# Expert layer of an attention and soft-mixture block: fp32r products replaced by products of scaled fp16 parts

## The chip, the cores and the metric

The kernel runs on one core of a Trainium2 chip. The metric is the device time of one execution in microseconds; lower is better. The kernel before took 1164.14 us (median of 3 runs, 1162.72 to 1166.11).

## What is computed

Two layers, both with a residual. `B, N, S, D = 16, 100, 361, 256`: 16 batches of 100 tokens, 256 wide.

```python
x = x + xattn(_layernorm(x), ctx, ctx, mask, ...)
# second layer; h is the doubly normalised x (norm_g, norm_b), 16 experts e, 64 slots s each
se = _layernorm(slot_embeds, slot_g, slot_b) * scale
logits = einsum('bnd,esd->bnes', h, se)
dispatch = softmax(logits, axis=1)                      # over tokens
combine = softmax(logits.reshape(b, n, -1), axis=-1)    # over all slots
slots = einsum('bnd,bnes->besd', h, dispatch)
gate = gelu(einsum('besd,edf->besf', slots, Wg) + bg)
up = einsum('besd,edf->besf', slots, Wu) + bu
eout = einsum('besf,efo->beso', gate * up, Wd) + bd     # f = 512, o = 256
x = x + einsum('bns,bso->bno', combine, eout)
```

## The kernel before

There are three phases, each a block of its own with one instruction stream per engine; a block ends when all of its engines have ended.

**Attention** (`attention_phase`) runs over the batches in a software pipeline. It writes `x1`, the residual, and prepares the slot embeddings. Its probabilities are already two fp16 parts.

**Routing** (`routing_phase`) is a pipeline over the batches with steps t = -2 to 17. Steps 3 to 11 are a hardware loop; the others are written out. In one step ACT copies the logits (`l_sb`), the first half of `combT`, then the normalised tokens of the next batch (L1108, signalling `xn_kept`), then more. GpSimd (POOL) multiplies the dispatch weights by their reciprocal sums (`disp_n`, L964) and then takes two inverse square roots (L973, L980), each of which VectorE (DVE) waits for in the middle of the two layernorms (L1033, L1041). Combine and dispatch weights go to DRAM. In steps 15 and 16 the first slots are already made (`first_slots`), in two rounds of four batches each, with a high and a low part (`first_slots_hi` on ACT, `first_slots_lo` on DVE). The parts of the weights of experts 0 and 1 are made by `weights_hi` and `weights_lo`: for expert 0 in step 1, for expert 1 at the end.

**Experts** (`expert_phase`) goes over 8 pairs of experts. A pair has two halves h (8 batches each) and in each half two experts e. One (h, e) is called a unit here, so there are 32 units. ROWS = 512 rows (8 batches by 64 slots) go through one unit:

- four steps c of 128 hidden columns. For each, TensorE (PE) makes gate and up with six 512-column matmuls each (L1539): the high part of the weights with the high and the low part of the slots, and the low part of the weights with the high part. ACT makes the gelu (L1486), DVE multiplies by up (L1430), ACT makes the high part of the product (`hid_h`, L1490), DVE the low part (`hid_l`, L1435). There are two PSUM banks each for gate and up, so gate of c waits for the product of c-2.
- after c = 0 and 2, PE makes a round of the next half's slots (`slots`, L1512: four 128-column matmuls from fp32 operands, which the trace shows as eight), ACT and DVE split them (L1473, L1406); after c = 1 and 3 a round of `combine` of the previous half (L1519, fp32) and DVE adds it (`combine_add`, L1415).
- then the down product, 48 matmuls of 256 columns (L1579), three for each of 4 row tiles t and 4 chunks c, in this order:

```python
DOWN_ORDER = [(0, range(FC - 1)), (2, range(FC - 1)), (0, [FC - 1]), (2, [FC - 1]), (1, range(FC)), (3, range(FC))]
```

So the first 18 matmuls need `hid_h` and `hid_l` of c = 0 to 2 only and the 19th needs those of c = 3. `down_done` is raised after the 36th and after the 48th, and DVE adds the bias each time (`eo`, L1453). In h = 0 the parts of `wd` are made during c = 1 (ACT, L1496) and c = 2 (DVE, L1441). The parts of the next pair's gate and up weights are made at the end of the unit of the same expert in h = 1: expert 0's after (1, 0), expert 1's after (1, 1) (L1274 on ACT, L1279 on DVE, after the second `eo`). PE waits for `wl_ready[e]` before the unit of expert e.

All high and low parts of this phase are fp32r (4 bytes). POOL issues the loads of weights, `disp` and `comb`; SP moves `eo` into `eo_pair`. Every engine goes through its stream in order, so an instruction waits behind everything written ahead of it.

## Time and profile before

| | us |
|---|---|
| median of 3 runs | 1164.14 |
| the profiled execution | 1163.88 |
| its span, first to last instruction | 1162.2 |
| attention, until about | 355 |
| routing, until about | 501 |
| experts, until the end | 661 |

The profiled execution is the one that the trace describes; its time is 1.7 us above its span, and 0.3 us below the median. "PE" is TensorE's matmuls and "PEld" its weight loads. The engine lines of the profile give busy time, share of the span and instruction count. In a timeline each row is a start, a duration, the engine, the line and the tiles out<-in, and in brackets the engine's idle time before it and what ended it. A matmul's duration includes its way through the array, so the pace of a stream is read from starts, not from durations.

### The profile page before, as it was taken

What the parts mean: (1) busy time and instruction counts of PE and PEld (TensorE: products, weight loads), DVE (VectorE), ACT (ScalarE), POOL (GpSimd) and SP (SyncE); (2) the same over time, 40 slices, a digit from 0 to 9 for tenths busy, and PEclk for the clock granted to TensorE, in tenths of its full rate; (3) what the DMA queues carried; (4) which work ended last, traced back from release to release, by engine and by line L of the source; (5) the groups of instructions that cost most, each with busy time, mean ns of one, the idle gap of its engine ahead of it and who ended that gap; (6) DMA issues with size and microseconds to landing.
All of it is one profiled execution on the core that took longest, in us unless ns stands there. A gap on an engine that the chain in (4) does not pass through costs nothing.

```text
span 1162.2 us, 22171 instructions
## 1 busy us (share of the span) xinstructions
PE 1063.1 (91%) x7172; PEld 869.9 (75%) x7172; DVE 698.5 (60%) x1247; ACT 576.3 (50%) x1084; POOL 332.6 (29%) x348
## 2 busy tenths in 40 slices
PE   5688999999877888789999999999999999999997
PEld 3466777777663444478888888888888888888885
DVE  5556777777636888544555555655645555556544
ACT  2376878778655788733433343433424334333421
POOL 5267767667664343210010010100100100100000
PEclk8789999999958999889999999999999999999998
DMA  8858778678403534432142242432331331422123
GB/s 208 183 120 142 168 156 159 155 140 172 88 2 96 145 99 112 122 129 65 41 132 75 56 117 74 107 103 76 113 92 41 113 93 41 131 74 54 47 57 83
DMA packets 115080, 121.50 MB, mean 105 GB/s; under 512 B 46633, under 2 KB 105445, under 8 KB 115029
## 3 DMA queue, kind: packets, MB, share of 16 engines
q1 hardware_dynamic: 100908, 79.07, 30.5%
q0 software_dynamic: 10960, 40.67, 11.5%
q10 hardware_dynamic: 3160, 1.11, 0.6%
q8 instruction: 28, 0.46, 0.2%
q14 instruction: 24, 0.19, 0.1%
HBM read 73.87 MB, written 29.93 MB: 89 GB/s over the span
## 4 chain that ended last, share of the span: by engine, by line
PE 55%; DVE 1%; issue 1%; ACT 0%; DVEq 0%; ACTq 0%
PE down L1579 16%; PE gate L1539 15%; PE up L1539 15%; PE mix L1519 5%; PE mix L1512 4%; DVE gate_sb L1430 0%; ACT hid_h L1490 0%; DVE hid_l L1435 0%; DVE wd_l L1441 0%; DVE x L1415 0%; ACT gate_sb L1486 0%; DVE slot_l L1406 0%; DVEq L1633 0%; DVEq L1429 0%; DVEq L1412 0%
## 5 line engine op out<-in xcount | busy, mean ns | idle before, releaser
L1486 ACT ACTIVATE gate_sb<-gate,bgu 128x512 f32<-128x512 f32 x128 | 88.1, 689 | 222.3 <-PE gate L1539 207.7
L402 POOL TENSOR_TENSOR p_l<-p_f,p_h 121x800 f16<-121x800 f32 (+1 forms) x96 | 163.7, 1718 | 80.4 <-ACT p_h L652 79.5
L1490 ACT ACTIVATE hid_h<-gate_sb 128x512 fp32r<-128x512 f32 x128 | 80.9, 632 | 178.0 <-DVE gate_sb L1430 178.0
L1430 DVE SCALAR_TENSOR_TENSOR gate_sb<-up,bgu,gate_sb 128x512 f32<-128x512 f32 x128 | 95.9, 749 | 103.1 <-PE up L1539 101.3
L486 DVE TENSOR_REDUCE head_max<-at_rows 100x2 f32<-100x722 f32 x124 | 112.9, 910 | 71.8 <-PE at_rows L730 69.8
L1579 PE MATMUL down<-wd_h,hid_h 128*128 128x256 f32 x512 | 150.7, 294 | 0.7 <-DVE hid_l L1435 0.7
L1435 DVE TENSOR_TENSOR hid_l<-gate_sb,hid_h 128x512 fp32r<-128x512 f32 x128 | 88.6, 692 | 93.6 <-ACT hid_h L1490 93.6
L1579 PE MATMUL down<-wd_l,hid_h 128*128 128x256 f32 x512 | 144.8, 283 | 0.0
L1579 PE MATMUL down<-wd_h,hid_l 128*128 128x256 f32 x512 | 144.8, 283 | 0.0
L1263 POOL DMA_DIRECT2D wd<-in_Wd x16 | 12.2, 766 | 320.8 <-DVE eo L1453 300.4
L1579 PEld LDWEIGHTS down<-wd_h,hid_h 128*128 128x128 f32 x512 | 98.0, 191 | 3.4 <-issue 1.0
L1453 DVE TENSOR_TENSOR eo<-down,bd 128x512 f32<-128x512 f32 x64 | 44.3, 692 | 93.3 <-PE down L1579 93.3
L1579 PEld LDWEIGHTS down<-wd_l,hid_h 128*128 128x128 f32 x512 | 98.2, 192 | 0.8
L1579 PEld LDWEIGHTS down<-wd_h,hid_l 128*128 128x128 f32 x512 | 98.1, 192 | 0.0
L647 ACT ACTIVATE p_f<-at_cols 121x800 f32<-121x800 f32 (+1 forms) x96 | 79.7, 830 | 30.4 <-PE at_cols L742 29.4
L1539 PE MATMUL gate<-slot_h,wgu_h 128*128 128x512 f32 x256 | 91.0, 436 | 4.0 <-PEq L1631 4.0
L730 PE MATMUL at_rows<-kt,qt 100*100 100x362 f32 x248 | 74.5, 383 | 12.2 <-DVE head_max L486 11.4
L652 ACT ACTIVATE p_h<-p_f 121x800 f16<-121x800 f32 (+1 forms) x96 | 83.6, 871 | 3.0
L1539 PE MATMUL gate<-slot_l,wgu_h 128*128 128x512 f32 x256 | 80.7, 397 | 0.0
L1539 PE MATMUL up<-slot_l,wgu_h 128*128 128x512 f32 x256 | 80.1, 394 | 0.0
L742 PE MATMUL at_cols<-qt,kt 104*121 104x200 f32 (+1 forms) x384 | 67.8, 303 | 13.4 <-DMA qt<-max_p 8.8
L1539 PE MATMUL up<-slot_h,wgu_h 128*128 128x512 f32 x256 | 80.0, 394 | 0.0
(165 smaller groups left out, 2279.1 us busy)
## 6 DMA issues: line engine op xcount, KB each, us to landing
eo_pair<-eo SPq DMA_DIRECT2D x128, 128.0 KB, 2.4
k_parts<-kq_n SPq DMA_DIRECT2D x16, 724.0 KB, 3.7
kt<-k_parts SPq DMA_DIRECT2D x32, 362.0 KB
wgu<-in_Wg POOLq DMA_DIRECT2D x16, 512.0 KB, 6.2
wgu<-in_Wu POOLq DMA_DIRECT2D x16, 512.0 KB, 6.9
wd<-in_Wd POOLq DMA_DIRECT2D x16, 512.0 KB, 5.2
combine<-combT SPq DMA_DIRECT2D x16, 400.0 KB, 4.0
dispatch<-dispT SPq DMA_DIRECT2D x16, 400.0 KB
```

Of the source, the lines that this page charges most:

```text
L402: nc.gpsimd.tensor_tensor(p_l[i][0:kn, :, 0:N], p_f[i][0:kn], p_h[i][0:kn, :, 0:N], ALU.subtract).then_inc(p_low, 1)
L486: nc.vector.tensor_reduce(head_max[:, :, r], bank[0:N, :, 0:S], AX.X, ALU.max).then_inc(max_ready, 1)
L647: nc.scalar.activation(p_f[u][0:kn].rearrange("k (g e) n -> k g (e n)", g=2), cols_ps[0:kn, :, 0:4 * N], ACT.Exp, scale=1.0 / SCALE_INV).t ...
L652: nc.scalar.activation(p_h[u][0:kn, :, 0:N], p_f[u][0:kn], ACT.Copy).then_inc(p_hi, 1)
L730: mm = nc.tensor.matmul(bank[0:N, c, 0:SW], q[0:ROWS_A, r, N * c:N * c + N], k[0:ROWS_A, r, :], start=True, stop=True)
L742: mm = nc.tensor.matmul(cols_ps[0:kn, e // 2, (e % 2) * 2 * N:(e % 2 + 1) * 2 * N], kt[t % NBUF][0:ROWS_B, r, j * KC:j * KC + kn], qt[t % ...
L1430: nc.vector.scalar_tensor_tensor(gate[c % 2][:], up_ps[c % 2][:], bu_col(bgu, pair, e, c), gate[c % 2][:], ALU.add, ALU.mult).then_inc(hid ...
L1435: nc.vector.tensor_tensor(hid_l[:, c, :], gate[c % 2][:], hid_h[:, c, :].bitcast(F32), ALU.subtract).then_inc(hidl_ready, 1)
L1486: nc.scalar.activation(gate[c % 2][:], gate_ps[c % 2][:], ACT.Gelu, bias=bg_col(bgu, pair, e, c)).then_inc(gelu_ready, 1)
L1490: nc.scalar.activation(hid_h[:, c, :], gate[c % 2][:], ACT.Copy).then_inc(hidh_ready, 1)
L1539: mm = nc.tensor.matmul(bank[:], wt[e][:, kc, i, c * P:(c + 1) * P], st[h][:, kc, e, :, :].rearrange("p b s -> p (b s)"), start=(k == 0), ...
L1579: mm = nc.tensor.matmul(down_ps[t // 2][:, t % 2, :], ht[:, c, t * P:(t + 1) * P], wt[:, c, :], start=(c == 0 and k == 0), stop=(c == FC - ...
```

## The change

1. The parts of the gate/up weights, down weights, slots and hidden values become fp16 instead of fp32r. As fp16 has a small range of exponents, each is scaled by a power of two that is computed from the data: maxima of each expert's weights on DVE (`max_gate_up`, 128x2048 elements each; `max_down`, 128x1024 each; `max_hidden_bias`), shared between partitions through DRAM by SP (`share_maxima`), and 14 small DVE instructions in a chain with eight points at which one waits for the previous (`expert_scales`). They sit: gate/up maxima in the down part of unit (0, 1), down maxima in that of (1, 0), `share_maxima` after it, `expert_scales` behind c = 2 of unit (1, 1); for the first pair in routing steps 1, 2, 12, 13 and 14.
2. Because the scales come that late, the parts of both experts' next gate/up weights are made at the end of unit (1, 1): on ACT both after the last `hid_h`, on DVE expert 0's after the first `eo` and expert 1's after the second.
3. The fp32 slot product becomes three fp16 products. The tokens are kept as `xn_h` (ACT, in place of the fp32 copy) and `xn_l` (POOL, a new 100x256 subtraction at the head of POOL's routing step, behind a wait for ACT's copy). The dispatch weights are loaded into a stage and split by POOL (`slot_weights_parts`: two copies and two subtractions of 100x512 for each half).
4. Subtractions that make a low part become scaled subtractions (one fused instruction each, as many elements). `wd` is loaded earlier, its bias apart. Norm gain and bias are scaled once at the end of attention. Several semaphores are merged. The numbers of units, steps and rounds, and the combine product, are as before.

The diff, cut to its core:

```diff
 routing_phase, POOL
+            if logit:
+                pool.wait_ge(xn_kept, n + 1)
+                nc.gpsimd.tensor_tensor(at_mid(xn_l, n), xn[:], at_mid(xn_h, n), ALU.subtract).then_inc(xn_low, 1)
             if weights:
...
+            if t == B - 2:
+                pool.wait_ge(keep["disp_first"][0], 16)
+                slot_weights_parts(nc, pool, keep, 0, 0)
 routing_phase, DVE
-            if t == 1:
+            if t in (1, 2):
+                max_gate_up(nc, dve, keep, t - 1, 0)
+            if t == B - 4:
+                for e in range(2):
+                    max_down(nc, dve, keep, e, 0)
+                max_hidden_bias(nc, dve, keep, 0)
+            if t == B - 2:
+                expert_scales(nc, dve, keep, 0)
+            if t == B - 1:
                 weights_lo(nc, dve, keep, 0, 0)
 routing_phase, ACT, step 15 (expert 0's was in step 1)
+                if t == B - 1:
+                    weights_hi(nc, act, keep, 0, 0)
                 nc.scalar.activation(l_sb[:], logits[0:N, :, :]...
+def slot_weights_parts(nc, pool, keep, h, hs):
+    for q in range(2):
+        bs = slice(BH * h + 4 * q, BH * h + 4 * q + 4)
+        nc.gpsimd.tensor_copy(keep["disp_h"][:, bs], keep["disp"][:, bs]).then_inc(keep["disp_parts"], 1)
+        pool.wait_ge(keep["disp_parts"], 4 * hs + 2 * q + 1)
+        nc.gpsimd.tensor_tensor(keep["disp_l"][:, bs], keep["disp"][:, bs], keep["disp_h"][:, bs], ALU.subtract)...
+def share_maxima(eng, keep, pair):
+    eng.wait_ge(keep["max_ready"], MAXIMA * pair + MAXIMA)
+    eng.dma_start(flat..., keep["maxima"][:]...).then_inc(keep["max_moved"], 16)
+    eng.wait_ge(keep["max_moved"], 32 * pair + 16)
+    eng.dma_start(keep["all_maxima"][:], flat.partition_broadcast(P)).then_inc(keep["max_moved"], 16)
+def expert_scales(nc, dve, keep, pair):
+    dve.wait_ge(keep["max_moved"], 32 * pair + 32)
+    nc.vector.tensor_reduce(top[:, 0:3, :]..., keep["all_maxima"][:].rearrange("q (p j) -> q j p", p=P), AX.X, ALU.max)
+    done(1)
...
 weights_hi / weights_lo
+    act.wait_ge(keep["scale_step"], SCALE_STEPS * pair + SCALE_STEPS)
+    nc.scalar.activation(keep["wgu_h"][e][:], keep["wgu"][e][:], ACT.Copy, scale=keep["w_scale"][...])
-    nc.vector.tensor_tensor(keep["wgu_l"][e][:], keep["wgu"][e][:], keep["wgu_h"][e][:].bitcast(F32), ALU.subtract)
+    nc.vector.scalar_tensor_tensor(keep["wgu_l"][e][:], keep["wgu"][e][:], w_scale, keep["wgu_h"][e][:], ALU.mult, ALU.subtract)
 expert_phase, tiles
-    wd_h = [sb(f"wd_h{e}", [P, FC, D], F32R) for e in range(2)]
+    wd_h = [sb(f"wd_h{e}", [P, FC, D], F16) for e in range(2)]
-    hid_h, hid_l = sb("hid_h", [P, FC, ROWS], F32R), sb("hid_l", [P, FC, ROWS], F32R)
+    hid_h, hid_l = sb("hid_h", [P, FC, ROWS], F16), sb("hid_l", [P, FC, ROWS], F16)
 expert_phase, DVE
+                        if h == 1 and e == 1 and c == 2 and not last:
+                            expert_scales(nc, dve, keep, pair + 1)
                     for g in range(2):
+                        if h == 0 and e == 1 and not last:
+                            max_gate_up(nc, dve, keep, g, pair + 1)
+                        if h == 1 and e == 0 and not last:
+                            max_down(nc, dve, keep, g, pair + 1)
                         dve.wait_ge(down_done, 2 * u + g + 1)
...
-                    if h == 1 and not last:
-                        weights_lo(nc, dve, keep, e, pair + 1)
+                        if h == 1 and e == 1 and not last:
+                            weights_lo(nc, dve, keep, g, pair + 1)
 expert_phase, ACT
-                    if h == 1 and not last:
-                        act.wait_ge(up_done, FC * u + FC)
-                        weights_hi(nc, act, keep, e, pair + 1)
+                    if h == 1 and e == 1 and not last:
+                        for x in range(2):
+                            act.wait_ge(up_done, FC * (u - 1 + x) + FC)
+                            weights_hi(nc, act, keep, x, pair + 1)
 expert_phase, PE
-                mm = nc.tensor.matmul(mix_ps[...], xn_all[:, b, m * P:(m + 1) * P], disp[:, b, :], start=True, stop=True)
+                for k, (xt, wt) in enumerate((("xn_h", "disp_h"), ("xn_h", "disp_l"), ("xn_l", "disp_h"))):
+                    mm = nc.tensor.matmul(mix_ps[...], keep[xt][:, b, ...], keep[wt][:, b, :], start=(k == 0), stop=(k == 2))
...
+                            if r < 2:
+                                pe.wait_ge(keep["disp_parts"], 4 * (hs + 1) + 2 * r + 2)
```

## Rows read from the trace of the kernel before

**Rows 1.** Profile page: engine totals, granted clock by slice, chain that ended last.

```profile
PE 1063.1 (91%) x7172; PEld 869.9 (75%) x7172; DVE 698.5 (60%) x1247; ACT 576.3 (50%) x1084; POOL 332.6 (29%) x348
...
PEclk8789999999958999889999999999999999999998
...
PE 55%; DVE 1%; issue 1%; ACT 0%; DVEq 0%; ACTq 0%
```

**Rows 2.** Timeline of PE over one unit of the expert phase.

```profile
699.59 0.47 PE L1579 MATMUL down<-wd_h,hid_h 128*128 128x256 f32 x1
699.89 0.28 PE L1579 MATMUL down<-wd_l,hid_h 128*128 128x256 f32 x1
...
705.53 0.63 PE L1539 MATMUL gate<-slot_h,wgu_h 128*128 128x512 f32 x2
...
708.28 1.05 PE L1512 MATMUL mix<-disp,xn 100*128 100x128 f32 x8
709.09 0.70 PE L1539 MATMUL gate<-slot_h,wgu_h 128*128 128x512 f32 x2
...
719.92 0.47 PE L1579 MATMUL down<-wd_h,hid_h 128*128 128x256 f32 x1
```

**Rows 3.** Timeline of PE in attention: first and last of 16 matmuls, 49 columns, fp16 stationary.

```profile
204.46 0.19 PE L762 MATMUL at_out<-v,p_h 121*128 121x49 bf16 x1
...
204.84 0.18 PE L762 MATMUL at_out<-v,p_l 121*128 121x49 bf16 x1
```

**Rows 4.** Timelines of PE, POOL, ACT and DVE in one step of the routing loop.

```profile
432.97 0.56 PE L1138 MATMUL rt_out<-ident,e_comb 100*128 100x100 f32 x4 [1.27 <-DVE dispT L1018]
...
440.63 0.56 PE L1138 MATMUL rt_out<-ident,e_comb 100*128 100x100 f32 x4 [1.26 <-DVE dispT L1018]
```

```profile
433.85 1.52 POOL L964 TENSOR_TENSOR disp_n<-e_disp,rz_slot 128x800 f32<-128x800 f32 x1 [2.91 <-DVE rz_slot L1012]
...
435.73 0.57 POOL L973 TENSOR_TENSOR rt_rs<-rt_ve,neg_half 100x1 f32<-100x1 f32 x1 [0.16 <-POOL rt_ve L969]
```

```profile
434.05 0.41 ACT L1108 ACTIVATE xn<-rt_nx 100x256 f32 x1
```

```profile
434.07 0.18 DVE L1030 BATCH_NORM_AGGREGATE rt_mv<-rt_st 100x2 f32<-100x6 f32 x1 [0.15 <-DVE rt_st L1027]
...
436.33 0.41 DVE L1033 TENSOR_SCALAR rt_y<-x,rt_mv,rt_rs 100x256 f32 x1 [0.33 <-POOL rt_rs L973]
```

**Rows 5.** Groups of instructions by line and shape: busy, mean ns | idle before.

```profile
L1002 DVE TENSOR_REDUCE neg_max<-l_sb 100x1 f32<-100x1024 f32 x16 | 19.4, 1214 | 1.3 <-ACT l_sb L1075 1.3
...
L383 POOL TENSOR_TENSOR v<-v_r,v 119x256 bf16<-119x256 f32 x16 | 10.7, 668 | 3.2 <-ACT v L638 3.2
...
L1279 DVE TENSOR_TENSOR wgu_l<-wgu,wgu_h 128x2048 fp32r<-128x2048 f32 x16 | 36.5, 2282 | 0.5 <-ACT wgu_h L1274 0.5
...
L1274 ACT ACTIVATE wgu_h<-wgu 128x2048 fp32r<-128x2048 f32 x16 | 30.5, 1907 | 0.0
```

**Rows 6.** Timelines of DVE and ACT at the end of routing, steps 14 and 15.

```profile
481.61 1.29 DVE L1018 COPY dispT<-rt_out 100x512 f32<-100x512 f32 x2 [3.31 <-PE rt_out L1152]
```

```profile
481.37 1.07 ACT L1075 ACTIVATE l_sb<-rt_logits 100x1024 f32<-100x1024 f32 x1
```

**Rows 7.** Timeline of DVE at c = 2 of a unit (1, 1).

```profile
736.10 0.75 DVE L1430 SCALAR_TENSOR_TENSOR gate_sb<-up,bgu,gate_sb 128x512 f32<-128x512 f32 x1 [0.71 <-PE up L1539]
737.55 0.69 DVE L1435 TENSOR_TENSOR hid_l<-gate_sb,hid_h 128x512 fp32r<-128x512 f32 x1 [0.70 <-ACT hid_h L1490]
738.16 0.68 DVE L1406 TENSOR_TENSOR slot_l<-mix,slot_h 128x512 fp32r<-128x512 f32 x1
```

**Rows 8.** Timeline of PE: two stretches that follow an idle time.

```profile
468.21 6.12 PE L1167 MATMUL rt_logits<-seT,rt_xnT 128*100 128x512 f32 x8 [2.94 <-ACT rt_xnT L1112]
...
477.46 3.68 PE L1167 MATMUL rt_logits<-seT,rt_xnT 128*100 128x512 f32 x8
...
501.37 1.19 PE L1539 MATMUL gate<-slot_h,wgu_h 128*128 128x512 f32 x2 [4.03 <-PEq L1631]
```

More of the change, by code:

```diff
@@ L940, in step @@
             weights, exps, logit, norm = stages(t)
+            if t == B - 3:
+                share_maxima(sp, keep, 0)
             if t == B - 4:
@@ L1269, in load_hidden_bias, with max_gate_up @@
     eng.dma_start(keep["bgu"][:, 1], a["bu"]).then_inc(keep["bias_in"], 16)
+def max_gate_up(nc, dve, keep, e, pair):
+    dve.wait_ge(keep["wgu_in"][e], 32 * pair + 32)
+    if not (isinstance(pair, int) and pair == 0):
+        dve.wait_ge(keep["max_moved"], 32 * pair)
+    dve.sem_inc(keep["waited"], 1)
+    nc.vector.tensor_reduce(keep["maxima"][:, 0, e:e + 1], keep["wgu"][e][:].rearrange("p c i f -> p (c i f)"), AX.X, ALU.max,
+                            apply_absolute_value=True).then_inc(keep["max_ready"], 1)
@@ L1389, in step @@
             if not last:
+                pool.wait_ge(wdl_ready[1], pair + 1)
+                pool.sem_inc(waited, 1)
+                load_down(pool, a, keep, 1, pair + 1)
+                load_slot_weights(pair + 1, 1, 4 * (2 * pair + 2))
                 for e in range(2):
@@ L1392, in step @@
                     pool.sem_inc(waited, 1)
-                    load_down(pool, a, keep, e, pair + 1)
+                    load_down_bias(pool, a, keep, e, pair + 1)
         pairs(pool, step)
```

286 lines of the change are left out of this document (202 added, 84 removed).

## The prediction, made before the changed kernel ran

> **What bounds the kernel now.** I read the page first [rows 1]. The reader is to see PE at 91% of the span, the granted clock at full speed from the 19th slice on, and a last chain that is PE for 55% of the span: the expert phase, 661 us, is one stream of matmuls. Routing is another kind of stage: its clock digits waver and, as the timelines show, no engine is full there, but a ring of short waits runs through PE, ACT, POOL and DVE. So a PE gain counts in full in the experts, and a few hundred ns in the ring count in routing.
>
> Then I read PE's timeline over one unit [rows 2]. It runs from 699.59 to 719.92, 20.33 us. From starts: the 47 down matmuls after the first take 5.64 us, 120 ns each; the 12 gate/up matmuls of one c take 2.75 us, 229 ns each; a round of slots takes 0.81 us and lengthens the gate behind it (0.70 against 0.63 us) by 0.07. 
>
> **TensorE's gain.** Sixteen attention matmuls of 49 columns with an fp16 stationary operand follow each other in 0.38 us / 15 = 25.3 ns, weight load included [rows 3]; 49 columns are 20.4 ns, so the rest is 4.9 ns. With that, 512, 256 and 128 columns cost 218, 112 and 58 ns. Per unit: 48 x 11 = 0.53 us in gate/up, 48 x 8.4 = 0.40 in down, and a round of slots goes from 0.81 + 0.07 to 12 x 0.058 = 0.70, twice 0.19 = 0.38. The combine stays. Sum 1.3 us, x 32 units = **-43 us**. Bounds: at the bare column rate 0.76 + 0.64 + 0.5 = 1.9, -61 us; if the 13 to 16 ns stay, as nothing here shows fp16 at these widths, only the slots, -12 us.
>
> The Trainium skill, "TensorE: Matmul & The Clock Gate", section "Back-to-back issue gap", gives N/2.4 + 2.5 ns for such matmuls; no run here shows it for fp16. By it the term would be -52 us and the forecast 9 us lower.
>
> **Routing: a subtraction in the ring.** In the steady step POOL begins `disp_n` at 433.85, ends its first root at 436.30, and DVE, which had waited for it, goes on at 436.33 [rows 4]. The new `xn_l` stands ahead of `disp_n` and waits for ACT's copy of the tokens, which ends at 434.46. It costs 0.67 us by the like 256-element subtraction [rows 5], so it ends at about 435.28 with 0.15 us for the wait, and all of POOL's step shifts by 1.43 us. DVE's L1033 has no slack there, and DVE's `dispT` copies, PE's next `combT` and ACT's next token copy come after it in the ring, so the period, 7.66 us from one `combT` to the next, grows to 9.1. About 14 steps: **+20 us**. Bounds: 0 if ACT's copy came earlier (its row speaks against that), 1.9 us a step = 27 if each handover is slow.
>
> **Routing: maxima, scales, weights.** A 1024-element maximum is 1.21 us and a 2048 one would be 2.28 [rows 5]. In steps 1 and 2, 4.6 us of maxima replace the 2.28 us `weights_lo` of step 1, but DVE has now 1.4 us more idle time per step: 0 net. Step 12 gets 2.5 us of maxima, 1.3 visible. The scales of step 14 (4.4 us, next part but one) begin at 478.3, where DVE has 3.3 us idle, and end at 482.7; ACT then makes the 1.9 us high weights before it copies the logits, which begins at 484.6 instead of 481.4 [rows 5, 6]: +3.2. The token copies, gain and bias scaling at the end of attention lie in waits of several us and cost 0. At the start of the experts PE must also wait for a copy and a subtraction of 512 elements on POOL, about 1 us each by twice 256 elements: +1.7. Together **+6 us** (3 to 12).
>
> **Experts: the chain of scales.** DVE at c = 2 of a unit (1, 1) [rows 7]: product at 736.10 = s, low part s + 1.45, slots s + 2.06 for 0.61, free at s + 2.7. Now the scales come: the 768-element maximum 0.95 us, then 13 small instructions. A small dependent one is 0.18 us after a gap of 0.15 [rows 4]; eight such steps are 2.7, the other five at about 0.1 are 0.5, first waits 0.3: 4.4 us. So c = 3, which would start at s + 3.3, starts at s + 7.1 and its low part is ready 2.25 us later, s + 9.35. PE wants it for the 19th down matmul: up of c = 2 ended at s - 0.2, then slots 0.7, gate/up 2.62, combine 0.83, 18 x 0.111: s + 5.95. **PE stalls 3.4 us.** Bounds for the chain 2.2 us (a small instruction every 0.1) to 6 (each with another 0.1 for its computed address): stall 1.2 to 5.
>
> **The clock.** In the trace an idle time of 2.94 us is followed by 8 matmuls in 6.12 instead of 3.68 us [rows 8], and one of 4.03 by a pair in 1.19 instead of 0.63 [rows 2, 8]: the granted level fell from 2.4 to 1.2 GHz. I expect that after 3.4 us: +2.5 us.
>
> **The parts of expert 0.** ACT begins them only after c = 3's high part, and ends at R + 1.2 if R is PE's restart; DVE must first do `eo` after 18 more matmuls. At the low level that is R + 3.8, and with 0.7 + 2.34 (L1279, fused) us R + 7.0, while PE is through its 30 matmuls at R + 5.9: stall 1.1 us (at full clock 1.9 us). Before, this work was done a unit earlier and cost nothing. A pair boundary so costs 3.4 + 2.5 + 1.1 = 7.0 us, 7 of them: **+49 us** (at full clock 5.3 each, 37).
>
> **Experts, small.** In h = 0 the `wd` part stands ahead of c = 3 on DVE (1024 elements, 1.2 us as the maximum of as many [rows 5]), and PE arrives 0.5 us earlier: 0.2 us in 16 units, **+3**. The maxima lie in DVE's wait for down; the first `eo` comes 1 us late, which its move has 3 us to absorb. SP's `share_maxima` needs two DMAs before c = 2, 9 us after it begins; nothing but the next unit's `eo` moves is queued behind it. POOL's splits (4 us) fall into the next unit's first steps and are wanted 20 us later. The wait on `disp_parts` should be met. If that cover were gone, each would stall PE by its own few us.
>
> **Sum.** 1163.9 - 43 + 20 + 6 + 49 + 3 = **1199 us** (the profiled execution is 0.3 below the median). The chance of this case, at 1190 to 1208, is 0.48.
>
> **Rivals.**
> *The clock holds* (0.22): idle times of 1.3 us in routing don't lower it [rows 4]. The boundary is 5.3 us: 1187.
> *The ring loses the clock too* (0.15): PE's gap per routing step grows from 1.3 to 2.7 us, near the 2.94 that was enough [rows 4, 8]. The logits, 3.7 us, would take 2.4 more, of which some 1 us is not covered, in 14 steps: 1213.
> *The scales hide* (0.13), the case on the other side. Place: DVE behind c = 2 of unit (1, 1). If small instructions overlap, PE doesn't stall there, the clock stays, and only expert 0's parts cost, 1.9 x 7 = 13: 1163, and 1145 at the bare column rate. It decides from 2.0 us per boundary, (43 - 29) / 7. Against it: the 0.15 us gap of dependent instructions [rows 4]; for it: DVE is 40% idle.
> *Matmuls overlap* (0.02): if fp16 matmuls overlapped in time as the fp32r ones seem to by their durations, gate/up would no longer hold the unit, and DVE and ACT's chain of 2.8 us per c would: about 16 us a unit, 1163.9 - 32 x 4 + 78 = 1114. Against: 49 columns keep the column rate [rows 3].
> The Trainium skill, same page and section, states about 131 ns per 512-column matmul in a sustained stream, which would make this rival true; no row here has such a pace, and 229 ns stands beside it.
>
> **The numbers.** About 0.3% (3.5 us) is what a measurement here can tell. Faster: most of *scales hide* and *overlap*, 0.12. Same: the edge of *scales hide* and of *clock holds*, 0.06. Slower: 0.82. The range takes in the forecast, the clock cases and their bounds, 1172 to 1215.
>
> **What would show it.** Gate/up starts 218 ns and down starts 112 ns apart. Routing period 9.1 us with DVE's L1033 waiting for POOL some 1.8 us. In each unit (1, 1) a PE idle time of 3.4 us ended by `hid_l` of c = 3, down matmuls at twice their spacing, then an idle time of 1 us ended by `wgu_l`. I am wrong if POOL's shift is absorbed in the ring, if the chain of scales is far from 4.4 us, or if fp16 matmuls don't gain.

## The result, and the profile after

The changed kernel takes **1220.87 us** (median of 4 runs, 1219.49 to 1224.61) against 1164.39 of the kernel before beside it: ratio 1.049, interval 1.0462 to 1.0518. Slower, as forecast, but by 56 us instead of 35, and outside the range of 1172 to 1215. The profiled execution is the slowest of the four, 1224.61 us with a span of 1222.9, so its trace shows 3.7 us more than the median.

The lines of the profile page that answer to [rows 1]:

```profile
PE 1040.0 (85%) x7428; PEld 689.5 (56%) x7428; DVE 795.7 (65%) x1409; ACT 600.7 (49%) x1084; POOL 402.4 (33%) x429
...
PEclk8889999999769898779999999999899899999999
...
PE 36%; DVE 10%; issue 5%; ACT 3%; DVEq 1%; DMA 0%; ACTq 0%; POOL 0%; POOLq 0%
```

PE's busy time fell by 23 us, so it did get faster; VectorE's (DVE) rose by 97 us, and in the last chain PE's share fell from 55% to 36% and DVE's rose from 1% to 10%. By phase, from the timelines:

| | before | after | difference | predicted |
|---|---|---|---|---|
| attention, until | 355.4 | 359.3 | +3.9 | 0 |
| routing, length | 146.0 | 173.8 | +27.8 | +24 |
| experts, length | 660.8 | 689.9 | +29.1 | +10.7 |

(The prediction's +1.7 at the start of the experts is counted with the experts.) Then I cut the expert phase into units. Each entry is the time from the first gate matmul to the first down matmul, and from there to the next unit's first gate; a middle pair is shown, or the span over the seven boundaries.

| unit | before | after | without any wait |
|---|---|---|---|
| (0, 0), (0, 1) | 14.39 + 5.94 | 13.55 + 6.08 | 13.44 + 5.24 |
| (1, 0) | 14.39 + 5.94 | 13.4 to 14.3 + 5.24 | 13.44 + 5.24 |
| (1, 1) | 14.38 + 5.94 | 13.44 + 13.2 to 14.3 | 13.44 + 5.24 |

So a unit is 1.65 us shorter where nothing waits (1.1 in the last two, which make no slots), 52 us over 32 units. All of that and 29 us more is lost: 60 us in the down part of unit (1, 1), 15 in h = 0, 3 in (1, 0), and 2 more in the first two units. PE at a boundary between pairs, from its timeline (start, duration, in brackets the idle time before and what ended it):

```profile
778.06 0.27 PE L1777 MATMUL down<-wd_h,hid_h 128*128 128x256 f16 x1
778.17 0.27 PE L1777 MATMUL down<-wd_l,hid_h 128*128 128x256 f16 x1
...
784.87 0.37 PE L1777 MATMUL down<-wd_h,hid_h 128*128 128x256 f16 x1 [4.68 <-DVE hid_l L1617]
...
791.78 0.59 PE L1740 MATMUL gate<-slot_h,wgu_h 128*128 128x512 f16 x2 [2.15 <-DVE wgu_l L1439]
```

And DVE behind c = 2 of that unit, which answers to [rows 7]; the chain of scales runs from 777.05 to 782.32:

```profile
776.45 0.68 DVE L1588 TENSOR_TENSOR slot_l<-mix,slot_h 128x512 f16<-128x512 f32 x1
777.05 1.52 DVE L1400 TENSOR_REDUCE top<-all_maxima 128x6 f32<-128x768 f32 x1
778.74 0.17 DVE L1403 TENSOR_SCALAR top<-top 128x4 f32<-128x4 f32 x1 [0.16 <-DVE top L1400]
779.06 0.16 DVE L1405 TENSOR_TENSOR top<-top,exponent 128x4 int32<-128x4 int32 x1 [0.15 <-DVE top L1403]
...
782.13 0.16 DVE L1426 SCALAR_TENSOR_TENSOR un_down<-top 128x2 f32 x1
782.32 0.75 DVE L1612 SCALAR_TENSOR_TENSOR gate_sb<-up,bu_s,gate_sb 128x512 f32<-128x512 f32 x1
783.98 0.75 DVE L1617 SCALAR_TENSOR_TENSOR hid_l<-gate_sb,hid_scale,hid_h 128x512 f16<-128x512 f32 x1 [0.90 <-ACT hid_h L1686]
...
788.52 0.75 DVE L1646 SCALAR_TENSOR_TENSOR eo<-down,un_down,bd 128x512 f32<-128x512 f32 x1 [3.00 <-PE down L1777]
789.18 2.34 DVE L1439 SCALAR_TENSOR_TENSOR wgu_l<-wgu,w_scale,wgu_h 128x2048 f16<-128x2048 f32 x1
```

The reader sees the two waits that were forecast, and between them a stretch in which down matmuls start 0.21 us apart until 787.60 and 0.109 after it: 14 of them take 2.85 us instead of 1.53. The granted clock was 0.50 from 785 to 787.5 us, the lower level of 1.2 GHz, and 1.00 before the wait and from 788 us. From starts, the boundary costs 4.84 (up to the 19th matmul) + 1.32 (clock) + 2.32 (weights) = 8.5 us.

In h = 0 nothing was expected to wait for long, but PE stands before the 19th down matmul there too:

```profile
722.74 0.27 PE L1777 MATMUL down<-wd_h,hid_h 128*128 128x256 f16 x1 [0.69 <-DVE hid_l L1617]
```

The steady routing step, which answers to [rows 4], from the timelines of DVE and POOL:

```profile
433.98 0.42 DVE L1074 TENSOR_SCALAR rt_y<-x,rt_mv,rt_rs 100x256 f32 x1 [1.77 <-POOL rt_rs L1010]
```

```profile
440.07 0.67 POOL L994 TENSOR_TENSOR xn_l<-rt_nx,xn_h 100x256 f32 x1 [3.80 <-ACT xn_h L1161]
440.70 1.52 POOL L1001 TENSOR_TENSOR disp_n<-e_disp,rz_slot 128x800 f32<-128x800 f32 x1
```

PE's matmuls for `combT` start 9.12 us apart (438.29, 447.41), 7.66 before: as forecast, with DVE's wait of 1.8 us. But at the end of routing the scales of step 14 are not where I had put them (DVE, then ACT, then PE):

```profile
503.41 1.29 DVE L1059 COPY dispT<-rt_out 100x512 f32<-100x512 f32 x2 [6.08 <-PE rt_out L1203]
504.61 1.48 DVE L1400 TENSOR_REDUCE top<-all_maxima 128x6 f32<-128x768 f32 x1
```

```profile
509.59 2.00 ACT L1433 ACTIVATE wgu_h<-wgu,w_scale 128x2048 f16<-128x2048 f32 x1 [7.05 <-DVE un_down L1426]
```

```profile
512.64 0.93 PE L1197 MATMUL rt_lT<-ident,l_sb 100*128 100x100 f32 x4 [7.87 <-ACT l_sb L1127]
```

They stand behind the `dispT` copies, so they fall after DVE's 6 us wait and not into it, and ACT's high weights and the logits' copy follow them. In step 15 DVE's low weights (2.34 us from 519.45) stand ahead of the `rz_slot` that POOL's last `disp_n` needs, and PE waits for that:

```profile
524.81 1.95 PE L1203 MATMUL rt_out<-ident,disp_n 128*100 128x128 f32 x8 [4.60 <-POOL disp_n L1001]
```

From the logits' copy to that `rz_slot` it is 11.4 us, 8.85 before (481.37 to 490.22).

### The profile page after: what moved, and what is told of

Same layout as the page of the kernel before. It is cut to its first block, busy times and chain, and to the rows that moved or that the text cites. A ratio compares the mean times of both kernels' runs of the same rounds, so it can differ in the third digit from the quotient of the medians.

```text
span 1222.9 us, 23562 instructions
## 1 busy us (share of the span) xinstructions
PE 1040.0 (85%) x7428; PEld 689.5 (56%) x7428; DVE 795.7 (65%) x1409; ACT 600.7 (49%) x1084; POOL 402.4 (33%) x429
## 4 chain that ended last, share of the span: by engine, by line
PE 36%; DVE 10%; issue 5%; ACT 3%; DVEq 1%; DMA 0%; ACTq 0%; POOL 0%; POOLq 0%
PE gate L1740 11%; PE up L1740 11%; PE down L1777 9%; PE mix L1712 3%; PE mix L1720 3%; DVE gate_sb L1612 3%; ACT hid_h L1686 2%; DVE hid_l L1617 1%; DVE wgu_l L1439 1%; DVE slot_l L1588 1%; DVE top L1400 1%; DVE x L1597 1%; DVE maxima L1353 1%; ACT slot_h L1667 0%; DMA disp<-dispatch 0%
## 5 line engine op out<-in xcount | busy, mean ns | idle before, releaser
L1686 ACT ACTIVATE hid_h<-gate_sb,hid_scale 128x512 f16<-128x512 f32 x128 | 92.4, 722 | 213.9 <-DVE gate_sb L1612 213.9
L1680 ACT ACTIVATE gate_sb<-gate,bgu,un_gate 128x512 f32<-128x512 f32 x128 | 99.0, 773 | 195.0 <-PE gate L1740 193.5
L1777 PE MATMUL down<-wd_h,hid_h 128*128 128x256 f16 x512 | 145.3, 284 | 45.8 <-DVE hid_l L1617 43.3
L1617 DVE SCALAR_TENSOR_TENSOR hid_l<-gate_sb,hid_scale,hid_h 128x512 f16<-128x512 f32 x128 | 99.7, 779 | 121.5 <-ACT hid_h L1686 121.5
L1777 PE MATMUL down<-wd_l,hid_h 128*128 128x256 f16 x512 | 145.5, 284 | 0.0
L1777 PE MATMUL down<-wd_h,hid_l 128*128 128x256 f16 x512 | 145.1, 283 | 0.0
L1612 DVE SCALAR_TENSOR_TENSOR gate_sb<-up,bu_s,gate_sb 128x512 f32<-128x512 f32 x128 | 95.8, 749 | 49.1 <-PE up L1740 42.0
L1740 PE MATMUL gate<-slot_h,wgu_h 128*128 128x512 f16 x256 | 76.7, 381 | 17.6 <-DVE wgu_l L1439 11.4
L761 PE MATMUL at_rows<-kt,qt 100*100 100x362 f32 x248 | 74.2, 382 | 13.2 <-DVE head_max L517 11.4
L773 PE MATMUL at_cols<-qt,kt 104*121 104x200 f32 (+1 forms) x384 | 68.2, 304 | 15.8 <-DMA qt<-max_p 11.4
L1740 PE MATMUL up<-slot_h,wgu_h 128*128 128x512 f16 x256 | 76.6, 381 | 0.0
L1740 PE MATMUL up<-slot_l,wgu_h 128*128 128x512 f16 x256 | 76.6, 381 | 0.0
```

Source lines behind the costliest of these rows:

```text
L761: mm = nc.tensor.matmul(bank[0:N, c, 0:SW], q[0:ROWS_A, r, N * c:N * c + N], k[0:ROWS_A, r, :], start=True, stop=True)
L773: mm = nc.tensor.matmul(cols_ps[0:kn, e // 2, (e % 2) * 2 * N:(e % 2 + 1) * 2 * N], kt[t % NBUF][0:ROWS_B, r, j * KC:j * KC + kn], qt[t % ...
L1612: nc.vector.scalar_tensor_tensor(gate[c % 2][:], up_ps[c % 2][:], keep["bu_s"][:, bass.ds(2 * pair + e, 1), c], gate[c % 2][:], ALU.add, A ...
L1617: nc.vector.scalar_tensor_tensor(hid_l[:, c, :], gate[c % 2][:], keep["hid_scale"][:, bass.ds(2 * pair + e, 1)], hid_h[:, c, :], ALU.mult, ...
L1680: nc.scalar.activation(gate[c % 2][:], gate_ps[c % 2][:], ACT.Gelu, bias=bg_col(bgu, pair, e, c), scale=keep["un_gate"][:, bass.ds(2 * pai ...
L1686: nc.scalar.activation(hid_h[:, c, :], gate[c % 2][:], ACT.Copy, scale=keep["hid_scale"][:, bass.ds(2 * pair + e, 1)]).then_inc(hidh_ready, 1)
```

## The experiments

My theory was the one of the prediction with larger sizes: local chains on DVE, each ended by a wait of PE, and a clock that falls behind the longest. The rivals: that the fp16 form itself gives nothing, and that DVE has no slack left, so that a loss moves to the next ring wherever one is cut. "Ratio" is to the kernel before, with its 95% interval. Unit times are written as above.

**The fp16 parts alone**

```diff
-    "wgu_h": [sb(f"wgu_h{e}", [P, 2, 2, F], F32R) ...]     (kernel before; so too wgu_l, slot_h/l, wd_h/l, hid_h/l)
+    "wgu_h": [sb(f"wgu_h{e}", [P, 2, 2, F], F16) ...]
```

> The kernel before with nothing changed but the type of the eight kinds of high and low parts in the experts, fp32r to fp16, without scales, maxima or fp16 slots. It measures TensorE's gain by itself. By the changed kernel's trace (216 and 109 ns per matmul instead of 229 and 120) a unit loses 1.15 us, 32 units 37 us, and earlier arrival at the 19th down matmul gives back some 0.3 us in 16 units: 1132. If the gain is lost because VectorE's and ScalarE's chain of a step now ends last everywhere, the unit stays above 20 us and the time above 1155.

Measured 1127.0 us, ratio 0.969 (0.9643 to 0.9735). Units are 13.88 + 5.24 (5.31 in h = 0), with no wait worth naming. So TensorE's gain is real: 37 us, where the gate/up and down parts of the forecast's term (0.53 + 0.40 us a unit) make 30. The losses come from what surrounds it. This version has no scales, so it holds only for data whose parts fit fp16's exponents, as the reference's do.

**The chain of scales left out.** Scales of the first pair are reused; maxima and their sharing stay.

```diff
-                        if h == 1 and e == 1 and c == 2 and not last:
-                            expert_scales(nc, dve, keep, pair + 1)
```

> The changed kernel without the chain of scales in the expert loop: the scales of the first pair are used for all pairs (so the kernel leaves out computing the others; maxima and their sharing stay). If the chain behind c = 2 makes the idle time of 4.7 us in unit (1, 1), and that idle time lowers the clock, both go: the down part of that unit falls from about 14 us to 5.2 plus a wait of some 2 us for wgu_l, 6.7 us less in 7 places, and the time is 1174. If only the idle time goes and the later matmuls stay slow for another reason: 1188. If something else (the longer chain through ACT) holds c = 3, the idle time stays at 3 us or more and the time above 1200.

Measured 1186.0, ratio 1.0167 (1.0128 to 1.0205): 35 us less, 12 us short of the expected. The down part of (1, 1) is 7.54 us, the clock stays up in it, and the wait for `wgu_l` remains. But three of seven units (0, 0) behind that wait took 15.24 instead of 13.55 us, and this execution was the fastest of five (1180.2). PE at that place (granted clock 0.50 from 773 to 776 us):

```profile
771.33 0.59 PE L1738 MATMUL gate<-slot_h,wgu_h 128*128 128x512 f16 x2 [2.14 <-DVE wgu_l L1439]
```

**And the weights of expert 0 back in unit (1, 0)**

```diff
-                        if h == 1 and e == 1 and not last:
-                            weights_lo(nc, dve, keep, g, pair + 1)
+                    if h == 1 and not last:
+                        weights_lo(nc, dve, keep, e, pair + 1)      (and weights_hi on ACT likewise)
```

> The kernel without the chain of scales (its median 1186), and besides the parts of expert 0's next gate/up weights made again at the end of unit (1, 0), as in the kernel before. Theory (the wait for wgu_l costs itself and a slow stretch behind it): the 2.15 us wait goes in 7 boundaries, and the 1.7 us that the next unit (0, 0) loses at the low clock in some of them: 7 x 2.15 + 5 x 1.7 = 24, so 1162. Rival (the wait goes, but the slow stretches have another cause): 1171. Second rival (a later item becomes late in its place, DVE's part of c = 0 in unit (1, 1)): 1180 or more.

Measured 1169.3 (10 runs), ratio 1.0027 (1.0003 to 1.005): 17 less, between theory (1162) and first rival (1171). The down part of (1, 1) is 5.24, and units (0, 0) all take 13.7, so the slow stretches went with the wait in front of them; but the second rival was right too in part: unit (1, 1) takes 14.34 instead of 13.44.

**Eighteen dummy matmuls in PE's wait**

```diff
+                        if h == 1 and e == 1 and not last and t == 0 and cs[0] == FC - 1:
+                            pe.wait_ge(gelu_ready, FC * u + 3)
+                            for _ in range(18):
+                                nc.tensor.matmul(gate_ps[0][:], wd_h[e][:, 0, 0:P], hid_h[:, 0, :], start=True, stop=True)
```

> The changed kernel with 18 matmuls of 512 columns (3.9 us of work whose result nobody reads) put ahead of the 19th down matmul in the 7 units (1, 1) where PE is idle for 4.7 us. If that idle time lowers the clock and the fall costs 1.7 to 3 us each time, the clock stays high, PE's added work hides in the wait and the kernel gets faster: about 13 us less than the changed one, 1208. If the slow matmuls behind the wait have another cause, the time is that of the changed kernel, 1221, or up to 7 us more.

Measured 1218.4, ratio 1.0467 (1.0424 to 1.0511), 2.4 us less. In the trace the down matmuls behind the filler run at full pace, so the idle time in front is what lowers the clock there; but five of the seven units (0, 0) then took 15.2 us instead of 13.55, as three did without the chain. A clock kept up at one place fell at the next wait, and little was won.

**The chain moved behind c = 3**

```diff
-                        if h == 1 and e == 1 and c == 2 and not last:
+                        if h == 1 and e == 1 and c == 3 and not last:
```

> The changed kernel with the whole chain of scales behind the low part and the sum of c = 3 instead of behind c = 2. Theory (it is one serial chain, scales, high weights, low weights, and only its place changes): no wait inside the down product, and a single wait of about 7.3 us for wgu_l at the end of the unit in place of 4.75 + 2.15 and the slow matmuls between; then a low clock over the first of gate/up. 1.4 us less per boundary before the clock, the clock +1.5 to 2.5: between 1211 and 1229, about the same as now. Rival (the chain can hide in DVE's wait for the down product): below 1200.

Measured 1228.8, ratio 1.0547 (1.0523 to 1.0572). PE has one wait in place of the two, as long as forecast (7.3), and starts behind it at the low clock:

```profile
790.85 1.01 PE L1740 MATMUL gate<-slot_h,wgu_h 128*128 128x512 f16 x2 [7.35 <-DVE wgu_l L1439]
```

The first part of unit (0, 0) then takes 14.8 to 16.5 us. The chain scales, high weights, low weights is serial, and moving it does not hide it.

**POOL's subtraction of the tokens at the end of its routing step, and left out**

```diff
-            if logit:                                      (head of POOL's step)
-                pool.wait_ge(xn_kept, n + 1)
-                nc.gpsimd.tensor_tensor(at_mid(xn_l, n), xn[:], at_mid(xn_h, n), ALU.subtract)...
+            (the same lines behind the second root; in the second kernel only a memset of xn_l before the first step)
```

> The changed kernel with POOL's new subtraction xn_l moved from the head of its routing step to its end, behind the two roots. If it is the subtraction in the ring that makes the routing step 9.12 us long instead of 7.66, the step is 7.7 us again, DVE's wait ahead of its first layernorm scaling falls from 1.77 to about 0.3 us, and the kernel takes about 20 us less than the changed one: 1201. If the longer step comes from the work that DVE and ACT got (maxima, the scaled copy of the logits), the step stays above 8.8 us and the time within 4 us of 1221.

> The changed kernel without POOL's subtraction in the routing step; the low part of the tokens is zero. Theory of the ring (the subtraction is all of the longer step): period 7.66 us, VectorE's wait for the inverse root 0.33, PE at the high clock as before, so 14 to 15 steps x 1.45 = 21 less: 1200. Rival (something else of the change, the scaled copies of ACT or the clock, holds part of it): period 7.8 to 8.1, 1204 to 1212.

At the end: 1212.6, ratio 1.0422 (1.0376 to 1.0469), 8 us less, between the two expectations (a step takes 8.09 us, not 7.7). Left out (the low part of the tokens is zero): 1211.4, ratio 1.04 (1.0361 to 1.0438). Left out, the period is back to 7.67 us (`logits` at 416.40, 424.07, 431.74, 439.40), and routing is 159.2 us long, against 171.3 to 174.7 (mean 172.9) in eight profiles with the changed kernel's routing (its own, and seven that change only the experts): about 14 us for the subtraction, not 20, since only the ten or so middle steps are limited by this ring. So the ring is as the theory has it, though the time is the one named for the rival (1204 to 1212). The median fell by 9.5 us only: in this profile the expert phase is 693.1 us long against 689.9, with one more unit at 15.25. At the end of the step the subtraction still costs 0.4 us a step. DVE and POOL there:

```profile
437.36 0.76 DVE L1082 TENSOR_SCALAR rt_y<-rt_y,rt_mv,rt_rs 100x256 f32<-100x256 f32 x1 [0.60 <-POOL rt_rs L1013]
```

```profile
437.30 0.67 POOL L1017 TENSOR_TENSOR xn_l<-rt_nx,xn_h 100x256 f32 x1
```

DVE's instruction is 0.41 us elsewhere and 0.76 beside this one. The Trainium skill, "SBUF — State Buffer", section "Who interferes with whom", says that DVE and GpSimd share a pair of ports, and that where both want it the one that issues first holds it for its whole instruction. These rows agree: DVE's instruction ends 0.15 us after POOL's.

**The scales of step 14 ahead of the dispT copies**

```diff
             for s in range(SLOTS_RT):                      (routing, DVE)
+                if t == B - 2 and s == AT_RT["dispT_out"][0]:
+                    expert_scales(nc, dve, keep, 0)
```

> The changed kernel with the scales of routing step 14 ahead of that step's dispT copies, in VectorE's 6 us wait, instead of behind them. Theory (the scales stand where ACT's high weights and the logits' copy wait for them): they end near 502.7 instead of 509.3, the logits' copy goes from 511.5 to about 504.6, PE's idle time of 7.9 us there to about 1, and the time falls by 7 us, 1221 to 1214. Rival (the DMA that brings the maxima, or the high weights themselves, hold the logits' copy): less than 3 us, 1218 or more.

Measured 1223.1, ratio 1.0475 (1.0451 to 1.0499): no gain. The logits' copy moved up by 4 us, not 7: the chain now ran beside POOL's `disp_n` and its splits of the first dispatch weights, and its small steps were stretched, as its second one, beside `disp_n` (498.23 to 499.75):

```profile
498.86 0.92 DVE L1403 TENSOR_SCALAR top<-top 128x4 f32<-128x4 f32 x1 [0.16 <-DVE top L1400]
```

The first gate matmul came at 529.6, inside the 528.4 to 533.7 of those eight profiles, and three units (0, 0) took 15.25 in this profile, whose execution was the slowest of five (1231.3). An edit worth 4 us is below what the differences in clock add.

**ACT's scales, and the fused subtractions, added to the fp16 kernel**

```diff
-    nc.scalar.activation(hid_h[:, c, :], gate[c % 2][:], ACT.Copy)
+    nc.scalar.activation(hid_h[:, c, :], gate[c % 2][:], ACT.Copy, scale=keep["one"][:])   (so too gelu, wd_h)
-    nc.vector.tensor_tensor(hid_l[:, c, :], gate[c % 2][:], hid_h[:, c, :], ALU.subtract)   (second kernel only)
+    nc.vector.scalar_tensor_tensor(hid_l[:, c, :], gate[c % 2][:], keep["one"][:], hid_h[:, c, :], ALU.mult, ALU.subtract)
```

> The kernel before with fp16 parts alone (1127), and ACT's gelu, high hidden part and high down part take their scale from a tile of ones. Nothing else. Theory (each ACT instruction with a scale from memory is 85 to 100 ns longer, and three such in the chain of h = 0 make the low part of c = 3 late): PE idle 0.1 to 0.3 us before the 19th down matmul in the units of h = 0, 16 x 0.2 = 3, so 1130; ACT's rows 770, 720 and 1140 ns instead of 690, 630 and 1040. Rival (the lengthening comes from the types or the clock, not from the pointer): rows and time as 1127.

> The same, and DVE's low parts of hidden and down weights fused with a scale from the tile of ones too. Theory (both lengthen the chain): PE idle about 0.4 us in each unit of h = 0 (less than the 0.69 of the changed kernel, since the fp32 slot products give DVE 0.2 us more per round), 16 x 0.4 = 6, so 1133. Rival (the 0.69 us come from the wait for maxima or from POOL, not from these instructions): no idle time, 1127 to 1130.

Measured 1130.1, ratio 0.971 (0.967 to 0.975), and 1134.0, ratio 0.9742 (0.9705 to 0.9779). Both as forecast. The units of h = 0 are 13.92 + 5.45 and 13.98 + 5.58 against 13.88 + 5.31. ACT's rows with the scale and nothing else changed:

```profile
744.91 0.72 ACT L1490 ACTIVATE hid_h<-gate_sb,one 128x512 f16<-128x512 f32 x1 [1.03 <-DVE gate_sb L1430]
746.43 0.78 ACT L1486 ACTIVATE gate_sb<-gate,bgu,one 128x512 f32<-128x512 f32 x1 [0.32 <-DVE hid_l L1435]
```

They are 0.63 and 0.69 without it.

**The down weights' parts one step c earlier; and DVE's alone, in its gap of c = 2**

```diff
-                        if h == 0 and c == 2:              (DVE; ACT from c == 1 to c == 0)
+                        if h == 0 and c == 1:
```

```diff
                         nc.vector.scalar_tensor_tensor(gate[c % 2][:], up_ps[c % 2][:], ...).then_inc(hid_ready, 1)
+                        if h == 0 and c == 2:
+                            (wd_l, unchanged)
                         dve.wait_ge(hidh_ready, FC * u + c + 1)
```

> The changed kernel with the parts of the down weights one step c earlier (ACT in c = 0, VectorE in c = 1). Theory (the 0.69 us waits in h = 0 are the sum of scaled instructions and the down weights' low part between c = 2 and c = 3; nothing else is full there): the down part of h = 0 goes from 6.08 to 5.24 us, 15 x 0.84 = 13 less, 1208. Rival (VectorE and ACT are behind in all of h = 0, and the work only moves its delay to c = 2): 0 to 5 less.

> The changed kernel with the low part of the down weights between VectorE's product and low part of c = 2, where it waits 0.90 us for ACT, instead of behind the low part. Theory (the 0.84 us per unit of h = 0 are VectorE's chain between c = 2 and c = 3, and any 0.9 us taken out of it gives them back): down parts of h = 0 at 5.24 to 5.4 us, 15 x 0.75 = 11 less, 1210; no new wait for the sums. Rival (as with the parts moved a whole step, another ring has no slack): 1218 or more.

A step earlier: 1249.0, ratio 1.0718 (1.069 to 1.0745), a clear miss. Most down parts of h = 0 did fall to 5.26, but the gate/up parts rose to 15.6 or 17.3 (19.0 once). PE and DVE there:

```profile
725.08 0.23 PE L1712 MATMUL mix<-disp_h,xn_h 100*128 100x128 f16 x1 [2.02 <-DVE x L1597]
```

```profile
722.96 1.28 DVE L1624 SCALAR_TENSOR_TENSOR wd_l<-wd,w_scale,wd_h 128x1024 f16<-128x1024 f32 x1
724.16 0.87 DVE L1597 SCALAR_TENSOR_TENSOR x<-mix,rz,x 100x256 f32<-100x256 f32 x2
```

The slots of c = 2 wait for DVE's sum of c = 1, which empties the bank that they share, and the down weights stood ahead of it. In the gap of c = 2, where DVE waits 0.90 us for ACT anyway: 1214.2, ratio 1.0404 (1.036 to 1.0448), 6.7 us less; units of h = 0 are 13.55 + 5.27 (one (0, 0) at 15.23). DVE goes from one instruction to the next, where it waited before:

```profile
730.80 0.75 DVE L1612 SCALAR_TENSOR_TENSOR gate_sb<-up,bu_s,gate_sb 128x512 f32<-128x512 f32 x1 [0.34 <-ACT gate_sb L1680]
731.47 1.28 DVE L1619 SCALAR_TENSOR_TENSOR wd_l<-wd,w_scale,wd_h 128x1024 f16<-128x1024 f32 x1
732.66 0.75 DVE L1624 SCALAR_TENSOR_TENSOR hid_l<-gate_sb,hid_scale,hid_h 128x512 f16<-128x512 f32 x1
```

The trace shows the full 0.81 us in each, 12 us; the median keeps 7.

**POOL's splits in the expert loop cut short** (three of four batches keep the first pair's parts)

```diff
+        if not isinstance(hs, int) or hs > 1:
+            bs = slice(bs.start, bs.start + 1)
```

> The changed kernel with GpSimd's splits of the dispatch weights in the expert loop cut to one of four batches (the other three keep the parts of the first pair). Theory (GpSimd's copies and subtractions stretch VectorE's instructions beside them, and that makes the sums of unit (1, 0) late): unit (1, 0) takes 13.44 instead of 13.9 us to its down product, and VectorE has no hid_l over 0.8 us: 7 x 0.45 = 3 less, 1218; the 0.69 us waits in h = 0 stay. Rival (unit (1, 0) has another cause): 1221 and the same rows.

Measured 1223.1, ratio 1.0489 (1.0456 to 1.0522): not told from the changed kernel. In the trace unit (1, 0) takes 13.44 to 13.63 us instead of 13.4 to 14.3, and DVE's longest `hid_l` 0.96 us instead of 1.68: as forecast, worth 2 us.

**The chain cut in two.** The six steps that ACT's weights and gelu need stay behind c = 2; the rest goes between the two `eo`; expert 0's low weights go ahead of the first `eo`. Expert 1's go into the down part of (0, 0) in the first kernel, behind the second `eo` in the second; the third is the first with POOL's load of expert 1's gate and up weights behind those of `wd` and `disp`.

```diff
-                            expert_scales(nc, dve, keep, pair + 1)
+                            expert_scales(nc, dve, keep, pair + 1, (0,))
+                    if h == 0 and e == 0 and not first:    (first and third)
+                        weights_lo(nc, dve, keep, 1, pair)
+                    if h == 1 and e == 1 and not last:
+                        weights_lo(nc, dve, keep, 0, pair + 1)
...
+                        if g == 0 and h == 1 and e == 1 and not last:
+                            expert_scales(nc, dve, keep, pair + 1, (1,))
```

> The changed kernel with the chain of scales cut in two (the six instructions that the weights and the gelu need stay behind c = 2; the rest goes between the two eo), the low weights of expert 0 ahead of the first eo, and those of expert 1 in the down part of unit (0, 0). Theory (PE waits as long as the chain delays c = 3): the first half is 1.5 + 5 x 0.31 = 3.0 us, so PE's wait before the 19th down matmul falls from 4.75 to 2.5 us, the one for wgu_l to 0.2, and a boundary costs some 3.2 us instead of 8.7: 7 x 5.5 = 38 less, 1183. Rival (the clock falls after 2.5 us too, or DVE is late in unit (0, 0) instead): 1193 to 1203.

> The kernel with the chain cut in two, but with the low weights of expert 1 back behind the second eo of unit (1, 1), so that GpSimd's queue of loads is released as early as in the changed kernel. Theory (the new wait of 1.5 to 7 us in unit (1, 0) came from the loads that this queue started later and that then ran beside the moves of eo): unit (1, 0) is back at 13.4 to 14.4 us, 20 us less than the first cut, 1202 to 1182; unit (0, 0) 13.6 to 14.6. Rival (the wait in unit (1, 0) came with the cut itself): 1198 or more.

> The first cut of the chain (1202), with GpSimd's loads of expert 1's gate and up weights behind those of the down weights and slots of expert 0, instead of ahead of them. Theory (the waits of 1.5 to 7 us in unit (1, 0) come from transfers bunched behind one late release): unit (1, 0) 13.4 to 14.4 us, 20 less, 1182. Rival (VectorE is full, and PE waits at another place): 1195 or more.

First: 1202.1, ratio 1.0304 (1.0283 to 1.0324), 19 us over its theory. The boundary came out as worked out, waits of 2.56 and 0.30 us: 8.3 to 8.6 us in the down part of (1, 1) where the clock holds, 9.3 to 9.6 where not. PE:

```profile
780.50 0.27 PE L1785 MATMUL down<-wd_h,hid_h 128*128 128x256 f16 x1 [2.56 <-DVE hid_l L1619]
...
784.23 0.59 PE L1748 MATMUL gate<-slot_h,wgu_h 128*128 128x512 f16 x2 [0.30 <-DVE wgu_l L1441]
```

But unit (1, 0) rose to 15.3 to 20.5, 21 us more over the seven than in the changed kernel (in an execution of 1213.2, the slowest of five), behind a new wait, for a transfer that was not in the way before:

```profile
747.81 0.43 PE L1728 MATMUL mix<-eo_pair,comb 128*100 128x256 f32 x1 [3.50 <-DMA eo_pair<-eo]
```

The loads queued on POOL behind the later `wl_ready` ran beside the moves of `eo`: the longest of those took 10.0 us from issue to landing (4.7 in the changed kernel, 2.4 the median in both), and from 740 to 745 us the DMA engines were busy all the time. Second, with the release put back: 1206.7, ratio 1.036 (1.0327 to 1.0393), a miss: (1, 0) is back at 13.4 to 14.4, but (0, 0) takes 14.7 to 19.3, with waits of PE for DVE's sums (`x`) of up to 2.8 us. That DVE enters it late, with the low weights still to do, is the likely reason. Third: 1190.0, ratio 1.0198 (1.0159 to 1.0237), between theory (1182) and rival (1195): (1, 0) at 13.4 to 14.4 as forecast, down parts of (1, 1) 8.0 to 9.6, (0, 0) 13.6 to 14.2. That is 31 us less than the changed kernel.

**The repairs together.** First kernel: the second cut, the down weights a step earlier, the subtraction at the end of the routing step. Second: the third cut, the down weights in the gap, the same subtraction.

> The two edits above together, and the tokens' subtraction at the end of GpSimd's routing step: the changed computation in full, with the named losses repaired as far as they are understood. Theory (the losses add up): 1221 - 39 - 13 - 8 = 1161, level with the kernel before at 1165. Rival (they cover each other: what one gives back, the next wait takes): 1175 or more.

> Both edits, and the tokens' subtraction at the end of GpSimd's routing step. Theory (now that each edit leaves the other rings alone, the losses add up): 1182 - 11 - 8 = 1163, level with the kernel before. Rival (they cover each other): 1175 or more.

First: 1228.4, ratio 1.0542 (1.0524 to 1.056): 67 us over the sum, with (0, 0) at 20.3 to 21.0 us. Two of its edits put more work on DVE at the start of (0, 0), and PE's waits there for DVE's sums reach 4.9 us. Second: 1168.2 (10 runs), ratio 1.0019 (0.9998 to 1.0039), against 1163 forecast: the changed computation in full, level with the kernel before. By ratios to the kernel before the single gains add up to 0.045, 52 us, and together they gave 0.047, 55 us: they add up, though unit (0, 1) now takes 14.15 us instead of 13.55, with waits of PE for DVE's sums.

## Why the prediction was wrong

The mechanism was the one that ran: a faster PE, a ring in routing, the chain of scales, the fall of the clock. The forecast failed in the size of three terms, and a larger gain of TensorE and a cheaper ring made up for only part of them. The step that failed most is *experts, small*: the scaled instructions were put at nothing, and the chain of ACT and DVE in h = 0 costs 15 us instead of 3. The chain of scales cost 60 us at the boundaries instead of 49, and the maxima, scales and weights of routing 16 instead of 6. Term by term:

- **TensorE's gain**, -43 us (its own parts, 0.53 + 0.40 + 0.38 us a unit, make -42). Too small: 12 gate/up matmuls take 2.59 us, 215.8 ns each, down 109 ns, a slot round 0.67 us: 1.65 us a unit, -52. The starts of the first gate and of the first slot matmul of a unit:

```profile
745.65 0.59 PE L1740 MATMUL gate<-slot_h,wgu_h 128*128 128x512 f16 x2
...
748.24 0.22 PE L1712 MATMUL mix<-disp_h,xn_h 100*128 100x128 f16 x1
```

The rule N/2.4 + 2.5 ns of the Trainium skill ("TensorE: Matmul & The Clock Gate", "Back-to-back issue gap"), which I had set beside the term and which the section calls the isolated gap, gives 215.8 and 109.2 ns: it was right in these streams too, and the attention rows misled me by 2 to 3 ns per matmul. The 131 ns of the same section do not occur here, so *matmuls overlap* falls.
- **The ring**, +20. The mechanism and the 9.1 us period were exact, the count was not: about 14 us, since the first and last steps are held by other waits. *The ring loses the clock too*: it does in some steps. Logits of 4.91 us instead of 3.68 leave the period at 9.12, as the wait behind them shortens; two of 5.19 and 5.51 us lengthen it to 9.56 and 9.88. The rival had put this at 14 us; here it is some 1.2 in these two steps.
- **Maxima, scales, weights of routing**, +6, of which 4.3 fall in routing and 1.7 in the first units. Measured: 27.8 - 14 = 14, and 2. The failed step is a place: I let the scales of step 14 begin "where DVE has 3.3 us idle", but they come behind the `dispT` copies in the code, after that wait. By the rows above the logits' copy was then held until 511.50, though the logits were ready at 502.9, 8.6 us instead of 3.2. With the early scales the copy came 4 us sooner, stretched as they were beside POOL. The second omission is DVE's low weights in step 15: I set the maxima against the 2.28 us that step 1 loses, but not the 2.34 us that step 15 gains, and 2.5 us more pass there. That this is the cause is read from the order of the rows; no run moved it. The rest, some 4 us, lies ahead of the last logits and was not taken apart.
- **The chain of scales**, PE stall 3.4. Right in kind, too small: 4.84. The chain is 5.27 us, not 4.4: the reduction of 768 strided elements takes 1.52 (taken as 0.95), and a dependent step 0.31 to 0.41. c = 3 itself takes 2.41 instead of 2.25.
- **Clock and weights of expert 0**, 2.5 + 1.1. Measured 1.32 + 2.32, the same 3.6: while the clock is low PE arrives later at a wait whose end is set by ACT and DVE. As the prediction had it, one eats the other. Boundaries: 8.6 on average against 7.0, +60 instead of +49. (Some units (0, 0) behind a boundary were 1.7 us longer in other profiles; none is in this one.)
- **Experts, small**, +3. This is the worst step. The 0.2 us was 0.95 us in each of 16 units, 15 us. I had described the scaled instructions as "one fused instruction each, as many elements" and costed the scale at nothing. The scale makes each 84 to 93 ns longer on ACT, with three in the chain, and some 60 on DVE (750 against 692). The Trainium skill, "ScalarE: Activation LUTs", section "What ACT_TABLE_LOAD costs", says that each operand taken from a [128,1] tile adds about 93 ns; the rows agree (773 against 689, 722 against 632). On the fp16 kernel ACT's part cost 0.18 us per unit of h = 0 and both 0.37. The rest, 0.58 us, most likely came with the slot products: with them in fp16 PE is 0.44 us earlier at the end of gate/up than in those runs (13.44 against 13.88), while a unit of h = 0 takes 19.63 us against 19.56, so the gain went into the wait. No run has the fp16 slots alone; what the move of the down weights by one place in DVE's stream shows is that this chain is the one that holds PE (5.27 instead of 6.08 us).
- **Not in the forecast at all**: POOL's splits "fall into the next unit's first steps and are wanted 20 us later". They were in time, but cost 2 us by stretching DVE's instructions. Attention ends 4 us later (356.1 to 360.6 in the sixteen profiles with the changed attention phase, 352.3 to 356.4 in the four with the old one); it was not tried why.

In sum against the forecast's +35: -9 (TensorE), -6 (ring), +10 (rest of routing, first units), +11 (boundaries), +12 (h = 0), +4 (attention), +3 (unit (1, 0)) give +60. The profiled executions differ by 60.7, the medians by 56.

*The scales hide*, the rival on the other side, is disproved by the chain's rows and by its removal (35 us less). *The clock holds* is disproved by the granted clock of 0.50 behind the 4.68 us wait, and by the filler, with which the same matmuls run at full pace.

## What to carry to other kernels

Before a faster engine is counted in full, work out how much slack the engines beside it have per step, at the new pace: here 1.65 us a unit was the gain, and everything that had been hidden by less than that came out. An instruction that only gains a scale operand still costs time; in a ring it is paid each turn. And a piece of code that is moved "into an idle time" must be looked up in the program's order, not only on the time line.

## What was not expected of the hardware

- The clock after a wait is not decided by the wait alone. Behind the same 2.15 us wait, units (0, 0) took 13.55 us in all seven boundaries of the changed kernel's profile and 15.24 in three of seven without the chain. Where one slow stretch was taken away (filler, chain), another appeared within a unit; where both waits were gone it stayed away. In six profiles of kernels that have the changed kernel's boundary it was none, none, one, one, two and three of seven. This blurs gains below some 5 us in this kernel.
- Beside a GpSimd instruction of 0.67 us, DVE's 100x256 instruction takes 0.76 instead of 0.41 us, and one of 128x4 elements beside `disp_n` (1.52 us) took 0.92 instead of 0.17.
- Which unit waits for which transfer depends on when the queue is released: loads that were harmless for seven pairs cost a unit up to 7 us when they started some 15 us later.
